# Three projection pieces instead of six beside attention, in a transformer block on one core

### What does this kernel compute?

```python
# x: (2, 2048, 256), _layernorm without gain
h = _layernorm(x)
q, k, v = split(h @ w_qkv)                 # 16 heads of 16
q = _layernorm(q, q_gamma, q_beta)         # over each head's 16 numbers
k = _layernorm(k, k_gamma, k_beta)
att = softmax(q @ k.T / sqrt(16))
x = x + _layernorm((att @ v) @ w_proj)
h = _layernorm(x)
y = silu(h @ sw1) * (h @ sw3) @ sw2        # shared expert
for e in the two best experts of h @ router_w.T + bias:
    y = y + weight_e * (silu(h @ w1[e]) * (h @ w3[e]) @ w2[e])
x = x + _layernorm(y)
```

### Which lines change?

Each of the three projections beside attention (Q and K of the first tile, of the second tile, and V of both tiles) ran as two pieces four half-steps apart: for Q and K one piece for each half of the 256 input features, for V one for each tile. Now each runs as one piece, and the three stand eight half-steps apart, at 16, 24 and 32. The matmuls, their order among themselves, and the buffers are the same. VectorE's stages follow the constants: the copies of Q and K move from half-steps 19 and 27 to 17 and 25, the normalisation from 28 to 26, and the copy of V from 35 to 33.

```diff
         PARTS = 6
         TURN = LAG + 4
-        X_AT, QK_AT, V_AT, TQ_AT = 10, ((14, 18), (22, 26)), (30, 34), (43, 47)
+        X_AT, QK_AT, V_AT, TQ_AT = 10, ((16, 16), (24, 24)), (32, 32), (43, 47)
         block = ctx.enter_context(nc.Block())
```

### What does the profiler show before the change?

The page is one execution under the profiler, slowest core; times in us unless marked ns, Lnnn a source line. Parts: engine busy times, 40 slices in busy tenths (PEclk is TensorE's granted clock), DMA queues, the critical chain, the costliest instruction groups (busy, mean ns, idle before and its releaser), DMA issues. The chain is left out here.

```text
span 1844.8 us, 30963 instructions
## 1 busy us (share of the span) xinstructions
PE 1680.7 (91%) x9530; PEld 698.9 (38%) x9531; DVE 518.2 (28%) x1464; ACT 1218.8 (66%) x1511; POOL 208.1 (11%) x354
## 2 busy tenths in 40 slices
PE   6679999999999999999999977699999999999994
PEld 4412222222222112121221236556666666666652
DVE  6631232222122000000000038555111111111388
ACT  3579999999999999999999953233222222222341
POOL 2100000000000000000000002211222222221373
PEclk9889999999999999999999987699999999999997
DMA  4412112211221211011111051141111111111353
GB/s 161 144 41 70 47 34 57 68 45 34 57 63 37 53 32 46 23 46 27 41 34 34 23 203 48 57 144 41 46 45 45 45 45 45 45 44 47 91 159 114
DMA packets 119014, 114.54 MB, mean 62 GB/s; under 512 B 47912, under 2 KB 102448, under 8 KB 118960
## 3 DMA queue, kind: packets, MB, share of 16 engines
q1 hardware_dynamic: 110560, 91.29, 16.7%
q0 software_dynamic: 7824, 22.55, 4.2%
q10 hardware_dynamic: 576, 0.03, 0.0%
HBM read 77.12 MB, written 36.70 MB: 62 GB/s over the span
## 5 line engine op out<-in xcount | busy, mean ns | idle before, releaser
L769 ACT ACTIVATE pr<-sc 128x1024 f32<-128x1024 f32 x1024 | 952.8, 1155 | 34.1 <-PE sc L668 32.8
L684 PE MATMUL acc<-pr,V 128*32 128x512 f32 x4096 | 546.4, 606 | 7.0 <-DVE acc_sb L785 6.2
L668 PE MATMUL sc<-Q,K 64*128 64x512 f16 x2048 | 366.3, 386 | 69.1 <-DMA V<-VF 24.5
L668 PEld LDWEIGHTS sc<-Q,K 64*128 64x128 f16 x2048 | 87.2, 93 | 576.7 <-ACT pr L769 520.9
L1991 PE MATMUL Y<-W,hT 128*128 (+1 forms) x832 | 198.7, 382 | 1.6 <-DVE O L2090 1.1
L1967 PE MATMUL GP<-W,xsT 128*128 (+1 forms) x416 | 197.6, 598 | 0.0
L1971 PE MATMUL UP<-W,xsT 128*128 (+1 forms) x416 | 195.9, 593 | 0.0
L785 DVE COPY acc_sb<-acc 128x512 f32<-128x512 f32 x32 | 22.1, 692 | 530.8 <-PE acc L684 530.8
L2043 ACT ACTIVATE hT<-HT 128x512 f32<-128x512 f32 x104 | 62.1, 597 | 164.0 <-PE HT L1980 164.0
L1991 PEld LDWEIGHTS Y<-W,hT 128*128 128x128 f32 x832 | 151.1, 192 | 19.4 <-issue 2.9
L2075 DVE TENSOR_TENSOR h<-h,UP 128x512 f32<-128x512 f32 x104 | 71.5, 687 | 278.2 <-PE UP L1971 278.1
(11 more groups left out here) (225 smaller groups left out, 1029.8 us busy)
## 6 DMA issues: line engine op xcount, KB each, us to landing
K<-KT SPq DMA_DIRECT2D x256, 64.0 KB, 2.1
YS<-ys SPq DMA_DIRECT2D x88, 128.0 KB, 1.7
VF<-V SPq DMA_DIRECT2D x16, 512.0 KB, 2.7
Q<-QT SPq DMA_DIRECT2D x256, 32.0 KB, 1.9
V<-VF SPq DMA_DIRECT2D x32, 256.0 KB, 2.9
W<-in_L_ffn_w SPq DMA_DIRECT2D x16, 512.0 KB, 11.0
KT<-HL SPq DMA_DIRECT2D x16, 256.0 KB, 2.6
QT<-HL SPq DMA_DIRECT2D x16, 256.0 KB, 2.6
```

What stands on the lines that cost most here:

```text
L668: ins = pe.matmul(sc[SC[s]][:, j * QC:(j + 1) * QC], K[head][rows, k * P:(k + 1) * P], Q[head][rows, c * QC:(c + 1) * QC], start=True, sto ...
L684: ins = pe.matmul(acc[i * VZ:(i + 1) * VZ, :], V32[head][:, k, :], pr[(s - HALVES + 1 + c) % NP][:, j * QC:(j + 1) * QC], start=(k == 0), ...
L769: nc.scalar.activation(pr[s % NP][:], sc[SC[s]][:], ACT.Exp, scale=LOGIT).then_inc(exp_done, 1)
```

### How long did it take before?

| | |
|---|---|
| time, median of 3 runs | 1844.91 us (1843.19 to 1845.02) |
| the profiled execution's own time | 1846.56 us |
| its span | 1844.8 us |
| TensorE (PE) busy | 1680.7 us (91%) |
| ScalarE (ACT) busy | 1218.8 us (66%) |
| VectorE (DVE) busy | 518.2 us (28%) |
| GpSimd (POOL) busy | 208.1 us (11%) |
| exponentials (L769) x1024 | 952.8 us busy, idle before them 34.1 us, 32.8 of it for scores (L668) |

### Faster or slower?

The edit hardly moved the run time (-0.45%).

| | before | after |
|---|---|---|
| median | 1844.97 us (6 runs) | 1836.26 us (6 runs, 1834.56 to 1839.91) |
| ratio after / before | | 0.9955, 95% interval 0.9940 to 0.9971 |
| span of the profiled execution | 1844.8 us | 1832.8 us |
| start to the first exponential | 101.44 us | 100.74 us |
| first batch's attention (to the second's first exponential) | 504.35 us | 499.11 us |

The ratio is 8.3 us less, 5.4 to 11.1 by its interval. The four lower lines are read from ScalarE's timeline: 599.85 - 100.74 = 499.11, and the last is the span less the sum of the others.

A forecast was written before the change was run, and what follows sets the result against it. The prediction took TensorE to set the time beside the first batch's attention. Merging saves 7.2 us, 2.4 us is given back, about 4.8 us less in sum: 1840.1 us expected, range 1837.2 to 1845.0.

The forecast's parts named there:

- TensorE is the limit from one piece to the next, so what it saves reaches the end.: Beside the first batch's attention TensorE sets the time, so what it saves reaches the end unless score buffers fill.
- 0.30 us saved per merging, 7.2 us in all.: The second half of a merged projection piece costs about 0.87 us instead of 1.17, three times a round, eight rounds.
- 0.1 us given back per piece: A merged piece delays its pair's second score beyond TensorE's lead, estimated at 0.7 to 0.9 us; 2.4 us over 24.
- 4.8 us less in sum.: Over the whole kernel: 7.2 us saved by merging less 2.4 us given back, about 4.8 us less.
- Nothing else on the path moves, so the total falls by the same.: Outside TensorE's work beside attention nothing on the path changes; VectorE's copies and the stores have slack.

### Why was the prediction wrong in its range, and right in its mechanism?

The prediction was 1840.1 us, range 1837.2 to 1845.0; the time came out at 1836.26 us, below the range.

**The main cause of the gain.** 5.2 us of the 8.7 come from the stretch where the second batch is projected beside the first batch's attention. TensorE sets the pace there, and the change makes its work cheaper without taking a column away. Attention runs in rounds of 64 half-steps; in a pair of half-steps TensorE multiplies two scores, then the values. A projection piece of two matmul instructions that stands between the two scores of a pair costs 1.17 us. Two further instructions in the same piece cost 0.86 us. The 0.31 us between them is paid once per piece: 0.11 us for cutting the pair's scores in two (0.32 + 0.32 us instead of 0.53), and 0.20 us at the piece's ends. That split was measured: with the six pieces unmerged but moved behind the values' matmuls, so that nothing is cut, a piece costs 1.06 us and four half-steps take 4.12 us instead of 4.23. Merging saves the whole 0.31 us three times in each of the eight rounds. Earlier places between scores save nothing: six pieces two half-steps earlier left a round at 62.77 us (62.76 before) and the total at a ratio of 1.0005 (0.9996 to 1.0014).

The Trainium skill, "TensorE: Matmul & The Clock Gate", section "Step-by-step: what each phase is for", says that in a stream the draining of one matmul overlaps the filling of the next, and that a single one cannot hide it. The trace agrees as far as it goes: a run of two instructions takes 1.06 us and a run of four 1.92 us, which is 0.43 us for each instruction and 0.20 us once. That the 0.20 us is this draining, no run here shows.

Point by point:

- *TensorE is the limit from one piece to the next, so what it saves reaches the end.* Right. Per round, 3 x 0.31 = 0.93 us saved less what was given back is the 0.64 us by which a round got shorter, 62.76 to 62.12 us.
- *0.30 us saved per merging, 7.2 us in all.* Right: 0.31 us, 7.4 us in 24 mergings.
- *0.1 us given back per piece, since three score buffers cap how far TensorE can run ahead of ScalarE (its lead).* Right in size: 0.29 us a round, seen as scores that wait for ScalarE ahead of the second and third piece (0.68 us instead of 0.53). That the lead is what pays for a piece was tested: with the merged pieces four half-steps apart ScalarE starved 0.83 and 0.85 us at the second and third instead of 0.38 and 0.39, a round took 62.91 us, and the gain was gone (ratio 1.0002, 0.9993 to 1.0012).
- *4.8 us less in sum.* Right for the first batch's attention (the stage): 504.35 us before, 499.11 and 498.80 us in two executions of the changed kernel, 5.2 to 5.6 us less than in the one trace of the kernel before.
- *Nothing else on the path moves, so the total falls by the same.* **This is the step that failed.** By medians the total fell by 8.7 us in one comparison and by 6.4 in another, 1 to 3.5 us more than the stage gave. What is over lies in code that the change doesn't touch. Behind attention, 767.89 us before became 761.83 and 767.05 us in the two traces of the changed kernel; ahead of attention, 101.44 us became 100.74 and 99.13. The part ahead varies with the execution: it took 98.91 us in a kernel that was no faster in all (the six pieces two half-steps earlier).

The part behind attention seems to hang on the moment at which attention ends, and not on the pieces. With all three pieces merged, and five unread exponentials added in the first round, the stage took 504.36 us, attention ended at 1076.22 us, about as before the change (1076.91), TensorE's granted clock in the next 20 us was 0.74 as before (0.83 in the changed kernel), the stretch behind it was 768.08 us, and the total came back to that of the kernel before (ratio 1.0003, 0.9994 to 1.0012). All four traces in which attention ended between 1076.2 and 1078.0 us have 767.9 to 768.1 us behind it; the four that ended at 1069.1 to 1073.2 us have 761.8 to 767.1, and of these the one that ended first has 767.05. So the moment parts the two groups, and doesn't order the second.

The clock changes there between its two levels, 1.2 and 2.4 GHz, and 0.74 and 0.83 are means over stretches at either. In the changed kernel TensorE waited 2.28 us for VectorE there, and the clock fell within this wait. It stayed at the lower level for some 7 us, in the kernel before for some 10 (read in stretches of 2 us). The Trainium skill, "TensorE: Matmul & The Clock Gate", section "What's actually happening", says that the gate judges activity in windows that run on by themselves and don't begin anew with a kernel. No run here shows these windows. By that rule the moment counted from the kernel's start would not settle the clock alone.

What stays open: the size of the remainder, and its cause. The stretch behind attention was 6.1 us shorter in one trace and 0.8 us in another of the same kernel. With three added exponentials instead of five the total fell by 2.9 us, as much as the stage (2.8), so nothing was over. The delayed kernels were timed on another chip, and the changed kernel without delay was not timed there. The two comparisons differ by 2 us, and the interval of either reaches down to about what the stage gave, so part of the remainder may be chance. How the moment turns into the clock was not tried apart from moving it.

The range was too narrow for another reason too: three runs of the kernel before were known, within 2 us of each other, while later ones lay between 1839.5 and 1849.2 us.

### What carries over to other kernels?

Where one engine interleaves two kinds of work, count what a switch costs from start to start in the timeline, not from the mean of an instruction: here it was 0.31 us for a piece of 1.17 us, and either merging pieces or moving them to where they cut nothing won back 0.64 us a round. A larger piece needs a larger lead: space the pieces so that the plain work between them just refills the buffers, since closer starves the consumer (0.83 us instead of 0.38) and at eight half-steps apart scores already waited 0.15 us for a free buffer. When a change shifts the start of a later stage in which TensorE starts and stops, allow a few us in the range for the clock it will be granted there.

### What did the runs show of the hardware?

- The granted clock of a stretch of unchanged code went with when that stretch began: 0.74 in its first 20 us in four traces where it began at 1076.2 to 1078.0 us, 0.83 in four where it began 3 to 9 us earlier.
- A wait of about one us for loaded values, within dense attention, could be followed by the lower clock, and need not be. With six pieces two half-steps earlier a wait of 1.13 us was followed by a granted clock of 0.72 from 226 to 232 us, with the merged pieces four half-steps apart one of 0.86 us by 0.53 from 605 to 608 us. In the kernel before the clock stayed at 1.00 there after 0.95 us, and with six pieces at odd half-steps after 1.24 us.
- Idle time shown for ScalarE was the same before and after (34.1 and 34.5 us), though TensorE kept it waiting some 5 us less; the gaps were inside rows that count as busy.
